# Reordering the prologue of an eight-core transformer layer: transposes, normalisation, weight loads and the last two V groups

**Trace summary.** How to read it: one execution, slowest core, us unless ns; L and a number is a source line. 1 busy time by engine, 2 the same in 40 slices (tenths; PEclk the granted TensorE clock), 3 DMA queues, 4 the chain that set the end, 5 groups by cost and what they waited for, 6 DMA issues and landing times.

```text
span 1314.6 us, 33976 instructions; the slowest of 8 cores (1294.2 to 1314.6 us)
## 1 busy us (share of the span) xinstructions
PE 1131.6 (86%) x13577; PEld 510.0 (39%) x13604; DVE 582.0 (44%) x1029; ACT 1127.1 (86%) x1190; POOL 91.7 (7%) x98
## 2 busy tenths in 40 slices
PE   1767999999999999999999999977888888878754
PEld 0554445445445444544544544421222222222121
DVE  6792343343333343333334334313564665655544
ACT  1445999899899999989999999999989989899933
POOL 4341001000100100100100000021000010010000
PEclk9987999999999999999999999999999999999986
DMA  9834001300500500500230000082101243143201
GB/s 242 209 117 89 2 11 61 47 11 11 98 10 11 90 11 11 98 11 11 71 38 10 11 10 10 12 153 62 38 2 42 74 137 109 69 153 122 73 10 64
DMA packets 72890, 79.56 MB, mean 61 GB/s; under 512 B 55840, under 2 KB 55968, under 8 KB 69664
## 3 DMA queue, kind: packets, MB, share of 16 engines
q0 software_dynamic: 36000, 49.30, 16.2%
q1 hardware_dynamic: 36448, 27.99, 8.2%
q10 hardware_dynamic: 288, 0.10, 0.1%
HBM read 64.91 MB, written 21.36 MB: 66 GB/s over the span
## 4 chain that ended last, share of the span: by engine, by line
PE 50%; ACT 18%; issue 12%; DMA 12%; DVE 6%; DVEq 0%; POOL 0%; ACTq 0%; SPq 0%; POOLq 0%
ACT PT_sb L977 18%; PE banks_ps L1161 13%; PE banks_ps L1048 9%; PE banks_ps L1179 9%; PE banks_ps L1147 6%; PE banks_ps L1035 6%; DMA zd<-zacc_sb 4%; DMA zc_sb<-zd 4%; PE banks_ps L1190 3%; DMA wq_sb<-wqkv 2%; DVE zacc_sb L666 1%; PE banks_ps L1082 1%; DVE stats_sb L732 1%; DMA out<-xhq_sb 1%; DVE xhq_sb L557 1%
## 5 line engine op out<-in xcount | busy, mean ns | idle before, releaser
L977 ACT ACTIVATE PT_sb<-banks_ps,negB_sb 128x1024 bf16<-128x1024 f32 x1024 | 1055.7, 1125 | 66.7 <-PE banks_ps L1163 60.1
L1179 PE MATMUL banks_ps<-PT_sb,v_sb 128*64 128x512 bf16 x1024 | 314.5, 389 | 12.4 <-DVE pvs_sb L673 7.4
L1181 PE MATMUL banks_ps<-PT_sb,v_sb 128*64 128x512 bf16 x1024 | 315.1, 390 | 0.0
L1161 PE MATMUL banks_ps<-qT_sb,kT_sb 64*128 64x512 bf16 x768 | 233.4, 384 | 29.5 <-ACT PT_sb L977 28.5
L1163 PE MATMUL banks_ps<-qT_sb,kT_sb 64*128 64x512 bf16 x768 | 234.1, 385 | 0.0
L1035 PE MATMUL banks_ps<-xhq_sb,wq_sb 128*64 128x320 bf16 (+2 forms) x2432 | 202.9, 310 | 29.5 <-DVE xhq_sb L557 18.6
L1035 PEld LDWEIGHTS banks_ps<-xhq_sb,wq_sb 128*64 128x64 bf16 x2432 | 130.8, 111 | 115.5 <-issue 96.5
L1147 PE MATMUL banks_ps<-PT_sb,onesb_sb 128*32 128x512 bf16 x2048 | 136.7, 387 | 17.5 <-DVE q_sb L650 11.1
L1048 PEld LDWEIGHTS banks_ps<-wq_sb,xhq_sb 128*64 128x64 bf16 x4096 | 120.4, 111 | 37.9 <-issue 37.2
L1048 PE MATMUL banks_ps<-wq_sb,xhq_sb 128*64 128x128 bf16 x4096 | 133.8, 222 | 0.2 <-DVE v_sb L643 0.2
L666 DVE TENSOR_TENSOR zacc_sb<-banks_ps,zacc_sb 128x512 f32<-128x512 f32 x96 | 66.4, 692 | 152.0 <-PE banks_ps L1147 152.0
(11 more groups left out here) (109 smaller groups left out, 782.7 us busy)
## 6 DMA issues: line engine op xcount, KB each, us to landing
PT_sb<-x SPq DMA_DIRECT2D x32, 512.0 KB, 5.6
zb_sb<-rd SPq DMA_DIRECT2D x64, 128.0 KB, 3.6
xhq_sb<-x POOLq DMA_DIRECT2D x16, 512.0 KB, 5.9
wq_sb<-wqkv POOLq DMA_DIRECT2D x24, 256.0 KB, 13.3
kv<-kT_sb POOLq DMA_DIRECT2D x6, 1024.0 KB, 4.5
kv<-v_sb POOLq DMA_DIRECT2D x6, 1024.0 KB, 10.2
kT_sb<-kv POOLq DMA_DIRECT2D x6, 1024.0 KB, 6.0
v_sb<-kv POOLq DMA_DIRECT2D x6, 1024.0 KB, 5.4
```

The source lines that it names most:

```text
L977: s.activation(out=PT_sb[:, (i % 16) * 1024:(i % 16) * 1024 + 1024], in_=score_ps[:, (i % 3) * 1024:(i % 3) * 1024 + 1024], func=AF.Exp, b ...
L1161: t.matmul(score_ps[:, o:o + 512], kT_sb[0:64, k0:k0 + 128], q[0:64, :], start=True, stop=True)
L1179: t.matmul(pv_ps[0:64, :], v_sb[:, vc:vc + 64], PT_sb[:, pt:pt + 512], start=a, stop=b, skip_group_check=True)
L1181: ins = t.matmul(pv_ps[64:128, :], v_sb[:, vc + 64:vc + 128], PT_sb[:, pt + 512:pt + 1024], start=a, stop=b, skip_group_check=True)
```

**Starting point.**

| | before |
|---|---|
| time, median of 3 runs | 1308.62 us (1305.08 to 1454.6) |
| time of the profiled execution | 1316.14 us |
| its span on the slowest core (core 6) | 1314.6 us |
| spans of all cores | 1294.2 to 1314.6 us |
| TensorE matmul busy | 1131.6 us (86%) |
| ScalarE busy | 1127.1 us (86%) |
| of it, the exponentials | 1055.7 us, 1024 times 1125 ns |
| VectorE busy | 582.0 us (44%) |
| GpSimd busy | 91.7 us (7%) |

**Task.**

```python
h = layernorm(x) * ln_gamma + ln_beta              # x: 4 x 4096 x 1024, float32
q, k, v = split(h @ w_qkv + b_qkv)                 # 16 heads of 64
attn = softmax(q @ k.T / sqrt(64))
a = x + (attn @ v) @ w_out + b_out
x = layernorm(x + a)
s = x @ Win + bin_                                 # 64 columns
g = einsum(relu(s[..., None] * W1 + b1), W2) + b2  # 16 hidden units each
x = layernorm(x + g @ Wout + bout)
```

**Modification.** TensorE transposes slabs 0 and 1 before the first projection, and from then on slab n + 2 behind the K and V groups of slab n, except slab 7, whose transposes stand between the K groups of slabs 6 and 7. The V groups of slabs 6 and 7 come behind K of slab 7: V of slab 6 before the bound, V of slab 7 behind both parts of the bound, each in a PSUM bank of its own; VectorE evicts the last one. Every fourth tile is normalised on ScalarE, as x * rstd + (-mean * rstd), for which VectorE writes -mean and ScalarE a 128x1 product. GpSimd no longer computes in the prologue; it issues the load of the second pair's weights once VectorE has normalised tile 19. ScalarE evicts the projections of slab n behind its work on slabs n + 1 and n + 2.

```diff
...
 def group0(n, r):
+    if n >= 6:
+        return 16 + (n - 6) + 2 * r
     return 3 * n + r if n < 4 else 12 + 2 * (n - 4) + r
...
             stats_sb = S1("stats_sb", [128, 24], F32)
             mv_sb = S1("mv_sb", [128, 16], F32)
             rstd_sb = S1("rstd_sb", [128, 8], F32)
+            nmean_sb = S1("nmean_sb", [128, 4], F32)
             nm_sb = S1("nm_sb", [128, 12], F32)
             nmb_sb = S1("nmb_sb", [128, 256], F32)
             zacc_sb = S1("zacc_sb", [128, 2 * 512], F32)
...
             tp_ps = score_ps.bitcast(BF16)
             bank0 = (misc_ps, pv_ps)
+            late_ps = (banks_ps[:, 2048:2560], banks_ps[:, 2560:3072])
             v_bn, v_stats, a_ln, a_rstd, v_xh, t_xt, a_xt = (
                 SEM1("v_bn"), SEM1("v_stats"), SEM1("a_ln"), SEM1("a_rstd"),
                 SEM1("v_xh"), SEM1("t_xt"), SEM1("a_xt"))
             v_xt = SEM1("v_xt")
-            g_xh = SEM1("g_xh")
-            t_g0, a_g0 = SEM1("t_g0"), SEM1("a_g0")
+            a_xh, a_nm, v_nm = SEM1("a_xh"), SEM1("a_nm"), SEM1("v_nm")
+            t_g0, a_g0, v_v0 = SEM1("t_g0"), SEM1("a_g0"), SEM1("v_v0")
             t_m, v_m = SEM1("t_m"), SEM1("v_m")
...
                     for j in range(32):
                         b = j % 8
                         if j >= 8 and j % 4 == 1:
-                            y.wait_ge(g_xh, normalised(j - 8)[1])
+                            y.wait_ge(a_xh, normalised(j - 8)[1])
                         elif j >= 8:
                             y.wait_ge(v_xh, normalised(j - 8)[0])
                         y.dma_start(out=xtile_sb[:, b * C:(b + 1) * C],
...
                             g.dma_start(out=kv_hbm[p, r], in_=src[:, kb:kb + T_FULL]
                                         ).then_inc(d_sp[p % 2], 16)
-                    def normalise(j):
-                        s8 = j % 8
-                        g.wait_ge(a_rstd, j // 2 + 1)
-                        if j >= 8:
-                            g.wait_ge(t_xt, 2 * (j // 4) - 2)
-                        g.tensor_scalar(
-                            xh_sb[:, s8 * C:(s8 + 1) * C], xtile_sb[:, s8 * C:(s8 + 1) * C],
-                            mv_sb[:, 2 * s8:2 * s8 + 1], rstd_sb[:, s8:s8 + 1],
-                            op0=ALU.subtract, op1=ALU.mult).then_inc(g_xh)
-
                     weights(0)
+                    g.wait_ge(v_xh, normalised(19)[0])
                     weights(1)
-                    for j in range(1, 32, 4):
-                        normalise(j)
-                    g.wait_ge(a_g0, 20)
+                    g.wait_ge(a_g0, 19)
+                    g.wait_ge(v_v0, 1)
                     spill(0)
                     for p in range(2, NPAIR):
                         if p == 2:
...
                     def aggregate(j):
                         if j >= 8:
                             v.wait_ge(a_rstd, (j - 8) // 2 + 1)
-                            v.wait_ge(g_xh, normalised(j - 8)[1])
+                            v.wait_ge(a_xh, normalised(j - 8)[1])
                         v.wait_ge(v_bn, j + 1)
                         v.bn_aggr(mv_sb[:, 2 * (j % 8):2 * (j % 8) + 2],
                                   stats_sb[:, (j % 2) * 12:(j % 2) * 12 + 12]).then_inc(v_stats)
+                        if j % 4 == 1:
+                            v.wait_ge(v_stats, j + 1)
+                            v.tensor_scalar(nmean_sb[:, j // 4 % 2:j // 4 % 2 + 1],
+                                            mv_sb[:, 2 * (j % 8):2 * (j % 8) + 1], -1.0, None,
+                                            op0=ALU.mult, op1=ALU.bypass).then_inc(v_nm)
                     def normalise(j):
                         s8 = j % 8
...
                     for ci in range(2, 4):
                         bound(0, ci)
                     negB(0)
+                    v.wait_ge(t_g0, 20)
+                    v.tensor_copy(v_sb[:, 7 * 512:8 * 512], late_ps[1]).then_inc(v_v0)
                     def split_bias(k):
...
                         s.wait_ge(v_stats, j + 2)
                         if j >= 8:
                             s.wait_ge(v_xh, normalised(j - 7)[0])
-                            s.wait_ge(g_xh, normalised(j - 7)[1])
+                            s.wait_ge(a_xh, normalised(j - 7)[1])
                         s.activation(out=r, in_=var, func=AF.Ln, bias=eps_ap).then_inc(a_ln)
                         s.wait_ge(a_ln, j // 2 + 1)
                         s.activation(out=r, in_=r, func=AF.Exp, scale=-0.5).then_inc(a_rstd)
...
                         s.wait_ge(t_g0, g + 1)
                         if r == 1:
                             s.copy(out=v_sb[:, n * 512:n * 512 + 512],
-                                   in_=bank0[g % 2]).then_inc(a_g0)
+                                   in_=late_ps[0] if g == 18 else bank0[g % 2]).then_inc(a_g0)
                         else:
                             s.activation(out=q_of(0, n) if r else kT_sb[:, n * 512:n * 512 + 512],
                                          in_=bank0[g % 2], func=AF.Identity,
...
                                                bias=betT_sb[:, kc:kc + 1])
                         ins.then_inc(a_xt)
-                    rstd(0)
-                    rstd(2)
-                    for n in range(8):
-                        if n < 7:
-                            rstd(4 * n + 4)
-                        scale_shift(n)
-                        if n < 7:
-                            rstd(4 * n + 6)
+                    def normalise(j):
+                        s8, k = j % 8, j // 4 % 2
+                        s.wait_ge(v_nm, j // 4 + 1)
+                        s.wait_ge(a_rstd, j // 2 + 1)
+                        s.activation(out=nmean_sb[:, 2 + k:3 + k], in_=nmean_sb[:, k:k + 1],
+                                     func=AF.Identity, scale=rstd_sb[:, s8:s8 + 1],
+                                     bias=0.0).then_inc(a_nm)
+                        s.wait_ge(a_nm, j // 4 + 1)
+                        if j >= 8:
+                            s.wait_ge(t_xt, 2 * (j // 4) - 2)
+                        s.activation(out=xh_sb[:, s8 * C:(s8 + 1) * C],
+                                     in_=xtile_sb[:, s8 * C:(s8 + 1) * C], func=AF.Identity,
+                                     scale=rstd_sb[:, s8:s8 + 1],
+                                     bias=nmean_sb[:, 2 + k:3 + k]).then_inc(a_xh)
+                    def slab(n):
+                        if n < 8:
+                            rstd(4 * n)
+                            normalise(4 * n + 1)
+                        if n >= 1:
+                            scale_shift(n - 1)
+                        if n < 8:
+                            rstd(4 * n + 2)
+                    slab(0)
+                    slab(1)
+                    for n in range(7):
+                        slab(n + 2)
                         if 1 <= n <= 4:
                             evac0(n - 1, 2)
                         evac0(n, 0)
-                        evac0(n, 1)
+                        if n < 6:
+                            evac0(n, 1)
+                    evac0(7, 0)
+                    evac0(6, 1)
                     def bound(p):
...
                         if r == 0:
                             t.wait_ge(a_xt, n + 1)
                             t.wait_ge(v_xt, n + 1)
-                        if g >= 2:
+                        if 2 <= g < 18:
                             t.wait_ge(a_g0, g - 1)
                         if r == 1:
-                            values(bank0[g % 2], 0, n * 512).then_inc(t_g0)
+                            values(late_ps[g % 2] if g >= 18 else bank0[g % 2], 0,
+                                   n * 512).then_inc(t_g0)
                         else:
                             k_or_q(bank0[g % 2], 0, r, n * 512).then_inc(t_g0)
...
                             for tt in range(4):
                                 j = 4 * n + tt
                                 if half == 0 and tt == 1:
-                                    t.wait_ge(g_xh, normalised(j)[1])
+                                    t.wait_ge(a_xh, normalised(j)[1])
                                 elif half == 0:
                                     t.wait_ge(v_xh, normalised(j)[0])
                                 for k in range(4):
...
                             ins.then_inc(t_xt)
                     transposes(0)
-                    for n in range(8):
+                    transposes(1)
+                    for n in range(6):
                         group(n, 0)
                         group(n, 1)
-                        if n < 7:
-                            transposes(n + 1)
+                        if n < 5:
+                            transposes(n + 2)
                         if n < 4:
                             group(n, 2)
+                    group(6, 0)
+                    transposes(7)
+                    group(7, 0)
+                    group(6, 1)
                     def bound(p, ci):
```

(11 more changed lines are left out.)

**Forecast.** The prediction took VectorE's work on 32 row tiles, with gaps from TensorE's order, to bound the prologue. It summed 8.5 + 4 + 2.3 - 3 to about 12 us off 1308.6, giving 1297 us, range 1286 to 1307.

**Outcome.** Run time went down by 0.81%.

The change gained 0.81%: the median over 20 runs went from 1308.83 to 1299.32 us, ratio 0.9919 with a 95% interval of 0.9897 to 0.994. The ratio leaves out executions in a slower state of the chip (up to 1454.6 us before and 1439.49 us after), which the medians include. The profiled execution took 1300.35 us, with a span of 1298.8 us on its slowest core (core 4). All of it comes from the prologue. Over the eight cores of each trace, the first exponential starts at a median of 120.6 us before and 109.7 after, 10.9 us earlier. From 1308.8 us that is 0.83%. From there to a core's end it is 1179.3 us before and 1177.6 after (medians; single cores lie between 1173 and 1197).

A forecast was written before the change was run, and what follows sets the result against it.

The forecast's parts named there:

- the gap: Prologue: VectorE's idle 8.5 us from 34.7 to 43.2, laid to slab 1's transposes behind the first K group, should go.
- GpSimd's absence: Prologue: without GpSimd's normalising, VectorE's 64 statistics instructions lose half of 0.12 us each, 4 us won.
- a V group: Prologue's end: one V group of 2.33 us leaves the chain between VectorE's last tile and the exponentials, 2.3 us off.
- new waits: Prologue: about 3 us lost, as ScalarE takes eight normalisations of roughly 1.1 us and VectorE's squares wait for its evictions.
- 118.8 us for the first exponential: Prologue: the stretch before ScalarE's first exponential, where the change acts, was taken as the first 118.8 us.
- the late load of the second pair's weights: Prologue: 1.5 MB of weights out of the queue, counted with the transposes in the 8.5 us off.
- The 0.55 us: End of the chain's DVE stretch: a statistics instruction takes 0.55 us, against an average of 0.673.
- The slower end: Prologue: ScalarE's longer stream delays K evictions, VectorE's squares stall, 10 us more, to 1319; slower by over 2%: chance 0.02.
- Nothing given back later: Behind the prologue: nothing changes, ScalarE's 1024 exponentials set the pace, so the gain should arrive whole.

**Why the prediction was right.**

**The main cause.** Before, VectorE, whose work on the 32 tiles ends only at about 98 us, stood still for 8.5 to 14.5 us (median of the eight cores 12.3) from about 35 us on. Two streams held it at the same point. In ScalarE's order the 1/sqrt for tiles 8 and 9 came behind the evictions of slab 0's K and V, which wait for the first weights (the first K group starts at a median of 40.2 us); in TensorE's order slab 1's transposes came behind those same projections. On the eight cores the wait follows the weights: the first K group starts at 36.7 to 42.2 us, and its start less the wait is 27.0 to 28.2 us on every one. The change moves both streams ahead by a slab, and the wait falls to 2.1 us. The proof is in three runs: TensorE's new order alone took 3.5% longer than the kernel before, the earlier 1/sqrt alone 2.0% longer, and both orders together 0.73% less (ratio 0.9927), with the first exponential at 109.9 us, beside 120.6 before and 109.7 with the whole change. Alone, each order closes a loop in which VectorE waits in every slab for the stream that was left behind. With only the load of the second pair's weights put off, the first exponential came 1.8 us sooner.

**Time and sum.** 1297 us was forecast and 1299.32 measured, a gain of 9.5 us between the medians against 12 (8.5 for the gap, 4 for GpSimd's absence, 2.3 for a V group, less 3 for new waits). The sum is closer than its terms, because their errors cancel, and that is luck. Read off the first exponential, the two orders gave 10.7 us (120.6 to 109.9), the late weights and late V groups together 3.7 more (to 106.2), and ScalarE's normalising took 3.5 back (to 109.7), from one execution of each kernel. The forecast's 118.8 us for the first exponential was the chain's; the timeline of that core has one at 117.75.

**The gap, named right but explained wrongly.** The prediction said that tile 8's normalising needs the second slab's transposes, and that putting two slabs of transposes first removes the gap. Tile 8 overwrites tile 0's buffer and needs only slab 0's transposes, long done; the trace's own releaser, ScalarE's 1/sqrt, was the first gate. With the transposes alone moved, the gap of 14.2 us on the slowest core stayed and came back at 6.8 to 9.7 us in every slab. The size was low as well: 8.5 us is core 6's gap, the smallest of the eight, and the median is 12.3. Of these, 2.1 us remain.

**The weights.** The prediction folded the late load of the second pair's weights into the same 8.5 us, and took it for 1.5 MB. In the first 60 us the queue moved 1.57 MB of both pairs' weights before and 0.79 MB of the first pair's after, so only 0.79 MB left. Alone it moved the first exponential by 1.8 us. On top of the two orders, with the late V groups beside it, the first exponential came 3.7 us sooner (109.9 to 106.2, GpSimd normalising in both). The wait for the 1/sqrt fell by 3.3 us there (4.6 to 1.3), since the first K group started at 37.6 us instead of 41.6. These are one execution each, and the landing of the first weights varies by several us between cores, so the 3.7 is rough, and no run parts the weights from the V groups in it.

**GpSimd's presence, 4 us forecast, a loss measured.** The forecast let GpSimd slow VectorE's statistics. Their two halves took 0.649 and 0.673 us beside GpSimd (the forecast's average was the second half alone) and 0.665 and 0.678 without it. The 0.55 us that the forecast took from the chain of waits for a faster one was a piece of an instruction: in VectorE's timeline the same one, at 79.29 us, took 0.67. Only VectorE's normalising gained, from 0.885 to 0.800 us on average, 2.0 us over 24 instructions. All of that lies in three of them: on the slowest core before the change those at 22.28, 24.99 and 98.05 us took 1.52, 1.40 and 1.52 us, while eight others that overlapped an instruction of GpSimd took about 0.80. The Trainium skill's "GPSIMD Engine Reference", Key points, says that GpSimd shares its SBUF interfaces with VectorE, with contention for instructions in a two-port performance mode or with two SBUF inputs. The trace agrees only in part: three of the eleven normalisings beside GpSimd were stretched, and what singled them out is not shown. Against that, ScalarE's form needs -mean from VectorE, 0.42 us a slab, of which about half is the wait for the mean just written. With GpSimd normalising and all else changed, the first exponential came at 106.2 us instead of 109.7 and the ratio was 0.9894 instead of 0.9919. The intervals of the two ratios overlap; the 3.5 us are one execution's of each, and 0.8 of them is a shorter wait for the 1/sqrt. VectorE's undisturbed slab, 9.01 us against 9.42, gives 3.3 us over eight slabs, so this part of the change gives back about 3 us.

**The V group off the path, 2.3 us forecast, none measured.** From the last tile's statistics to the first exponential it is 20.98 us before and 21.03 after (medians). With both orders changed and the V groups left where they were it is 20.65; with the V groups and the weights late as well, and GpSimd still normalising, 20.53. TensorE's timelines show why, first before the change (core 6, 84 to 120 us), where the last tile's statistics are joined at 94.86:

```profile
97.08 3.04 PE L1035 MATMUL banks_ps<-xhq_sb,wq_sb 128*64 128x512 bf16 x16 [2.40 <-DVE xhq_sb L557]
99.85 2.60 PE L1048 MATMUL banks_ps<-wq_sb,xhq_sb 128*64 128x128 bf16 x64
102.38 1.96 PE L1082 MATMUL banks_ps<-ident_sb,attnT_sb 128*128 128x128 bf16 x32
106.69 2.43 PE L1035 MATMUL banks_ps<-xhq_sb,wq_sb 128*64 128x512 bf16 x16 [2.35 <-DVE xhq_sb L557]
108.85 3.19 PE L1048 MATMUL banks_ps<-wq_sb,xhq_sb 128*64 128x128 bf16 x64
```

These are K and V of slab 6, the transposes of slab 7, K and V of slab 7 (K6, V6 and so on). After the change (core 4, 84 to 108 us), with the statistics joined at 90.33:

```profile
90.81 2.30 PE L1064 MATMUL banks_ps<-xhq_sb,wq_sb 128*64 128x512 bf16 x16
92.94 1.95 PE L1077 MATMUL banks_ps<-wq_sb,xhq_sb 128*64 128x128 bf16 x64
94.73 1.89 PE L1064 MATMUL banks_ps<-xhq_sb,wq_sb 128*64 128x512 bf16 x16
96.55 1.96 PE L1112 MATMUL banks_ps<-ident_sb,attnT_sb 128*128 128x128 bf16 x32
100.86 2.69 PE L1064 MATMUL banks_ps<-xhq_sb,wq_sb 128*64 128x512 bf16 x16 [2.35 <-DVE xhq_sb L559]
103.29 2.94 PE L1077 MATMUL banks_ps<-wq_sb,xhq_sb 128*64 128x128 bf16 x64
```

These are K5, V5, K6, the transposes of slab 7, K7 and V6. With the transposes a slab ahead, K5 and V5 have slipped into the stretch behind the last tile, where K6 and V6 stood before, and V6 stands where V7 did, ahead of the bound. The number of K and V groups behind the last tile rose from four to five.

**New waits, 3 us forecast.** VectorE waits 1.7 to 3.1 us for the eviction of the last Q before it squares it, and the -mean, which the forecast did not name, costs 3.3 us in all; together 5 to 6.4 us. The wait for Q comes with the new order: with both orders alone and GpSimd normalising it is 1.65 us on every core. Against it, the squares of the first three blocks of Q fell from 1.75 us to 0.9 in the same kernels, with GpSimd at work or not; why is not shown. ScalarE's normalisations took 1.24 us each instead of the estimated 1.1. The slower end that the forecast named, 10 us of squares stalling behind late evictions, shows only as these few microseconds.

**Nothing given back later.** The 1024 exponentials take 1055.6 us after and 1055.7 before, and the prologue's 10.9 us lie within the interval of the ratio, which is 7.9 to 13.5 us of 1308.8.

**What to carry to other kernels.**

When engines that execute in order pass slabs in a ring, a lead must be given to all streams of the ring at once; given to one, it turned a single wait of 12 us into a wait in every slab. Read the releaser that the trace names beside the idle time before looking for one in the program, and then look for the second gate behind it. Before moving work from an idle engine to another, count what the new form asks of the engine that bounds: here a 128x1 instruction of 0.15 us cost 0.42 us, about half of it because it waits for its neighbour's result.

**What the runs showed of the hardware.**

VectorE's 0.154 us instruction on one column cost 0.42 us. It starts 0.32 us after the start of the 0.21 us instruction that makes its input, where an independent one starts after 0.12 us, so 0.20 us are the dependence; the next instruction starts 0.17 us after it and runs 0.05 us longer.

GpSimd at work beside VectorE (4.25 us an instruction on average) left the statistics unchanged and stretched few of the normalising instructions: on core 6 before the change, those at 22.28, 24.99 and 98.05 us took 1.52, 1.40 and 1.52 us, beside GpSimd's instructions of 22.07 and 94.19 us, and eight others beside GpSimd took about 0.80. With GpSimd normalising in the new order too, on core 7, those at 21.41 and 24.13 us took 1.52 and 1.40 us, and the others beside it about 0.80.
